# A decoder layer on eight cores: the last group's down projection by sequence, three result norms applied on GpSimd, and new call orders

### What is the reference?

```python
# x: (64, 128, 256) f32; self attention of 16 heads of 64; cross attention of 16 heads of 16 on 4 kv heads
x = _layernorm(x + _L0_attn_ref(x, q_w, q_b, k_w, k_b, v_w, v_b, l_w, l_b))      # softmax over the query axis
x = _layernorm(x + _L0_xattn_ref(x, ctx, ctx, side, mask, Wq, Wk, Wv, Wo, time_bias_weight))
x = _layernorm(x + _L0_ffn_ref(x, W_fc, W_proj))

def _L0_ffn_ref(x, W_fc, W_proj):
    h = jnp.square(jax.nn.relu(jnp.einsum('bsd,fd->bsf', x, W_fc)))   # 1024 hidden
    y = jnp.einsum('bsf,df->bsd', h, W_proj)
    def step(mem, _):
        reset = spike_fn(mem - THRESHOLD)
        mem_new = BETA * mem + y - reset * THRESHOLD
        return (mem_new, spike_fn(mem_new - THRESHOLD))
    _, spks = jax.lax.scan(step, jnp.zeros_like(y), None, length=5)
    return jnp.sum(spks, axis=0) / 5
```

### Which lines change?

Four things are done. In the last group the steps 14 and 15 of the down product are done by sequence: both steps of sequence 0, then both of sequence 1; before, each step did both sequences. `norm_result` of groups 0 to 2 keeps its three small operations on VectorE, and the two `tensor_scalar` that apply the norm go to GpSimd (`result_normed`), with two new waits on `out_ready` where VectorE writes the moments again. VectorE counts three levels of sequence 0 before the first of sequence 1, where it counted two. And the call lists of all five engines are put in another order.

```diff
+            def add_down(c, f, b, first):
+                return add_product3(y_part(c // STEPS, b), [h[:, c % 2, f % 2, b * P:(b + 1) * P] for h in (h_hi, h_lo)],
+                                    [wpj_hi[:, f, :], wpj_lo[:, f, :]], first, f == FT - 1)
...
+            def last_down(c, b):
+                pe.wait_ge(h_ready, c + 1)
+                r = c % STEPS
+                for f in (2 * r, 2 * r + 1):
+                    last = add_down(c, f, b, False)
+                if b:
+                    last.then_inc(y_mm, 1)
+                elif r == STEPS - 1:
+                    last.then_inc(y_first_mm, 1)
...
 # TensorE's list, its end
-            x2_transposed(3); ffn_up(12); ffn_up(13); ffn_up(14); ffn_up(15); ffn_down(12); ffn_down(13); ffn_down(14)
-            ffn_down(15)
+            x2_transposed(3); ffn_up(12); ffn_up(13); ffn_up(14); ffn_up(15); ffn_down(12); ffn_down(13)
+            last_down(14, 0); last_down(15, 0); last_down(14, 1); last_down(15, 1)
...
-            def norm(i, k, r, dst):
+            def norm_root(i, k):
                 base = LN_OPS * k + 1
                 dve.wait_ge(guess_ready[i], k + 1)
...
-                dve.wait_ge(ln_step[i], base + 3)
+
+            def norm(i, k, r, dst):
+                norm_root(i, k)
+                dve.wait_ge(ln_step[i], LN_OPS * (k + 1))
                 for b in range(G):
                     last = dve.tensor_scalar(dst[:, b, :], r[:, b, :], mv[:, i, b, 0:1], rstd[:, i, b:b + 1],
                                              ALU.subtract, ALU.mult)
...
             def norm_result(g):
-                norm(2, g, x2[:, g % X2_BUFS], x2[:, g % X2_BUFS]).then_inc(out_ready, 1)
+                norm_root(2, g)
...
             def last_moments(b):
                 dve.wait_ge(level_counted[b], SPIKE_STEPS)
+                dve.wait_ge(out_ready, GROUPS - 1)
...
             def residual_spikes(g):
                 dve.wait_ge(counted, SPIKE_STEPS * (g + 1))
+                dve.wait_ge(out_ready, g)
                 norm_moments(2, g, x2[:, g % X2_BUFS])
...
 # VectorE's list, its end
-            maxima_x(30); maxima_x(31); square(8); square(9); sums_x(30); sums_x(31); spikes(1); norm_result(0)
-            residual_spikes(1); square(10); square(11); residual_x(3); norm_x(3); norm_result(1); x2_rest(3)
-            spikes(2); square(12); hidden_rest(12); square(13); square(14); hidden_rest(13); residual_spikes(2)
-            hidden_rest(14); square(15); hidden_rest(15); norm_result(2); last_level(0, 0); last_level(0, 1)
-            last_level(1, 0); last_level(0, 2); last_level(1, 1); last_level(0, 3); last_level(1, 2); last_level(0, 4)
-            last_level(1, 3); last_moments(0); last_level(1, 4); last_moments(1); last_norm(0); last_norm(1)
+            square(7); x2_rest(2); maxima_x(29); norm_result(0); sums_x(28); sums_x(29); maxima_x(30); maxima_x(31)
+            square(8); sums_x(30); sums_x(31); spikes(1); square(9); square(10); residual_spikes(1); square(11)
+            residual_x(3); norm_x(3); norm_result(1); x2_rest(3); spikes(2); square(12); hidden_rest(12); square(13)
+            hidden_rest(13); residual_spikes(2); square(14); square(15); hidden_rest(14); hidden_rest(15)
+            norm_result(2); last_level(0, 0); last_level(0, 1); last_level(0, 2); last_level(1, 0); last_level(1, 1)
+            last_level(0, 3); last_level(1, 2); last_level(0, 4); last_level(1, 3); last_moments(0); last_level(1, 4)
+            last_moments(1); last_norm(0); last_norm(1)
...
+            def result_normed(g):
+                r = x2[:, g % X2_BUFS]
+                pool.wait_ge(ln_step[2], LN_OPS * (g + 1))
+                for b in range(G):
+                    last = pool.tensor_scalar(r[:, b, :], r[:, b, :], mv[:, 2, b, 0:1], rstd[:, 2, b:b + 1],
+                                              ALU.subtract, ALU.mult)
+                last.then_inc(out_ready, 1)
...
 # GpSimd's list, its end
-            weights_normed(28); weights_normed(29); h_rest(7); weights_normed(30); weights_normed(31); h_rest(8)
-            h_rest(9); h_rest(10); h_rest(11)
+            weights_normed(26); weights_normed(27); h_rest(7); weights_normed(28); weights_normed(29)
+            weights_normed(30); weights_normed(31); h_rest(8); result_normed(0); h_rest(9); h_rest(10); h_rest(11)
+            result_normed(1); result_normed(2)
...
 # ScalarE's list, its end
-            hidden_part(12); hidden_part(13); relu(14); relu(15); hidden_part(14); hidden_part(15); rsqrt_guess(2, 2)
-            x2_times_steps(3); last_guess_at(0); last_guess_at(1)
+            rsqrt_guess(3, 1); x2_part(3); relu(12); relu(13); hidden_part(12); hidden_part(13); x2_times_steps(3)
+            relu(14); relu(15); rsqrt_guess(2, 2); hidden_part(14); hidden_part(15); last_guess_at(0)
+            last_guess_at(1)
...
 # SyncE's list, its start
-            first_in(); piece(0); piece(1); piece(2); value_bias_in(); piece(3); piece(5); piece(4); piece(6)
-            piece(7); piece(8); piece(10); piece(15); piece(11); piece(9); piece(12); piece(16); constants_in()
+            first_in(); piece(0); piece(1); piece(2); value_bias_in(); piece(3); piece(4); piece(6); piece(5)
+            piece(8); piece(7); piece(12); constants_in(); piece(10); piece(9); mask_in(0); piece(11); piece(13)
...
```

More of the change, by code:

```diff
@@ L340, in queries_stacked @@
                     stack_rows(q_stack[:, r], r, q2_lo, q2_hi, (0, 1, 1), q_stacked[jp])
-            first_in(); piece(0); piece(1); piece(2); value_bias_in(); piece(3); piece(5); piece(4); piece(6)
-            piece(7); piece(8); piece(10); piece(15); piece(11); piece(9); piece(12); piece(16); constants_in()
[L344 to L350, removed]
+            first_in(); piece(0); piece(1); piece(2); value_bias_in(); piece(3); piece(4); piece(6); piece(5)
+            piece(8); piece(7); piece(12); constants_in(); piece(10); piece(9); mask_in(0); piece(11); piece(13)
+            mask_in(1); piece(15); piece(16); x_parts_in(1); side_in(); piece(14); context_in(0); residual_in(0)
+            piece(22); piece(18); piece(21); piece(17); piece(20); x_parts_in(2); piece(19); keys_sent(0)
+            keys_stacked(0); context_in(1); piece(23); residual_in(1); queries_stacked(0, 0); x_parts_in(3)
+            queries_stacked(0, 1); residual_in(2); queries_stacked(1, 1); keys_sent(1); context_in(2); mask_in(3)
+            queries_stacked(1, 0); keys_stacked(1); mask_in(2); keys_sent(2); residual_in(3); context_in(3)
+            keys_stacked(2); queries_stacked(2, 0); keys_sent(3); queries_stacked(2, 1); keys_stacked(3)
+            queries_stacked(3, 0); queries_stacked(3, 1); result_out(0); result_out(1); result_out(2)
+            last_result_out(0); last_result_out(1)
             sp.wait_ge(out_stored[0], 16 * 2)
@@ L614, in ffn_down @@
                         for f in (2 * r, 2 * r + 1):
-                            last = add_down(f, b, f == 0)
-                        if r == STEPS - 1 and b == 0:
-                            last.then_inc(y_first_mm, 1)
+                            last = add_down(c, f, b, f == 0)
                 else:
@@ L620, in ffn_down @@
                         for b in range(G):
-                            last = add_down(f, b, f == 0 and b == 0)
+                            last = add_down(c, f, b, f == 0 and b == 0)
                 last.then_inc(y_mm, 1)
+            def last_down(c, b):
[7 more added lines that the diff above has]
+                    last.then_inc(y_first_mm, 1)
             keep_warm(13); qk_proj(0); qk_proj(1); v_proj(0); scores_self(0); qk_proj(2); qk_proj(3); v_proj(1)
@@ L655, in _ @@
-            ffn_up(10); ffn_down(7); ffn_up(11); weights_T(30); weights_T(31); heads_out(3, 0); weighted_values(14)
+            scores_x(12); v_proj(14); context_self(12); weights_T(10); qk_proj(28); weights_T(11); scores_x(13)
+            ffn_up(0); scores_self(13); weighted_values(4); weighted_values(5); qk_proj(29); attn_out(12); ffn_up(1)
+            weights_T(12); queries(2); scores_x(14); scores_x(15); weights_T(13); ffn_up(2); ffn_down(0); qk_proj(30)
+            weights_T(14); scores_self(14); context_self(13); keys(3); qk_proj(31); attn_out(13); v_proj(15)
@@ new lines, in _ @@
+            scores_x(16); heads_out(1, 0); weights_T(15); scores_x(17); weighted_values(6); weighted_values(7)
+            scores_self(15); context_self(14); heads_out(1, 1); values_and_times(3); weights_T(16); attn_out(14)
+            scores_x(18); scores_x(19); weights_T(17); context_self(15); ffn_down(1); scores_x(20); x2_transposed(1)
+            scores_x(21); weights_T(18); attn_out(15); ffn_up(3); weighted_values(8); weights_T(19); ffn_up(4)
+            weighted_values(9); x1_transposed(3); scores_x(22); scores_x(23); weights_T(20); queries(3); ffn_up(5)
@@ new lines, in _ @@
+            weights_T(21); ffn_down(2); ffn_down(3); weights_T(22); ffn_up(6); weights_T(23); heads_out(2, 0)
```

(71 more changed lines are left out.)

102 lines of the change are left out of this document (11 added, 91 removed).

### Where does the old version spend its time?

How to read it: one execution, slowest core, us unless ns; L and a number is a source line. 1 busy time by engine, 2 the same in 40 slices (tenths; PEclk the granted TensorE clock), 3 DMA queues, 4 the chain that set the end, 5 groups by cost and what they waited for, 6 DMA issues and landing times.

```text
span 255.8 us, 6207 instructions; the slowest of 8 cores (255.1 to 255.8 us)
## 1 busy us (share of the span) xinstructions
PE 241.8 (95%) x2098; PEld 218.0 (85%) x2098; DVE 162.7 (64%) x565; ACT 203.1 (79%) x764; POOL 84.6 (33%) x82
## 2 busy tenths in 40 slices
PE   8989989999999999999999999999999999997970
PEld 8888979899988999888987889989989898887960
DVE  2467435567434784556498825447885877897996
ACT  3599968667859999889699799989998799963531
POOL 7002432112023333413403434616256564653000
PEclk9999999999999999999999999999999999999996
DMA  7976960487133010035605100740014400010021
GB/s 155 301 245 136 295 117 3 60 284 130 23 125 83 3 42 3 0 102 131 145 0 149 39 1 20 172 143 1 3 37 110 103 0 4 0 45 0 3 81 42
DMA packets 12127, 21.32 MB, mean 83 GB/s; under 512 B 1856, under 2 KB 2624, under 8 KB 12096
## 3 DMA queue, kind: packets, MB, share of 16 engines
q1 hardware_dynamic: 12096, 20.93, 31.1%
HBM read 14.63 MB, written 3.15 MB: 69 GB/s over the span
## 4 chain that ended last, share of the span: by engine, by line
PE 77%; DVE 7%; ACT 7%; DMA 3%; issue 3%; POOL 1%; SPq 1%; ACTq 0%; DVEq 0%; POOLq 0%
PE bank_y L368 14%; PE bank_qk L363 13%; PE bank_pt L363 7%; PE bank_scores L447 6%; PE bank_hc L458 6%; PE bank_pt L541 5%; PE bank_hc L363 4%; DMA pT<-in_weights 3%; PE bank_qk L517 3%; PE bank_scores L532 3%; PE bank_qk L379 2%; PE bank_pv L558 2%; PE bank_pv L567 2%; ACT p_sb L761 2%; PE bank_qk L486 2%
## 5 line engine op out<-in xcount | busy, mean ns | idle before, releaser
L1131 POOL TENSOR_TENSOR p_sb<-p_sb,rsum 128x512 f32<-128x512 f32 x32 | 34.5, 1081 | 53.8 <-DVE rsum L974 53.8
L761 ACT ACTIVATE p_sb<-p_sb,negmax 128x128 f32<-128x128 f32 x128 | 49.7, 394 | 1.6 <-DVE negmax L967 1.2
L708 ACT ACTIVATE e_sb<-bank_scores,negmax 128x128 f32<-128x128 f32 x128 | 45.0, 384 | 5.6 <-DVE negmax L899 5.6
L1108 POOL TENSOR_TENSOR vn<-v_sb,rsum 128x512 f32<-128x512 f32 x16 | 18.0, 1124 | 84.8 <-DVE rsum L905 83.9
L967 DVE CUSTOM_DVE_ANT_0 p_sb<-bank_scores,tbias 128x128 f32<-128x128 f32 x128 | 29.1, 286 | 11.4 <-PE bank_scores L532 5.8
L708 ACT ACTIVATION_READ_ACCUMULATOR e_sb<-bank_scores,negmax 128x1 f32 x128 | 28.6, 224 | 0.0
L899 DVE TENSOR_REDUCE negmax<-bank_scores 128x8 f32<-128x1024 f32 x16 | 19.5, 1216 | 8.4 <-PE bank_scores L447 8.4
L761 ACT ACTIVATION_READ_ACCUMULATOR p_sb<-p_sb,negmax 128x1 f32 x128 | 24.5, 192 | 0.0
L768 ACT COPY pT<-bank_pt 128x512 f32<-128x512 f32 x28 | 16.5, 589 | 4.7 <-PE bank_pt L541 4.7
L447 PE MATMUL bank_scores<-q_sb,k_sb 64*128 64x128 f32 x256 | 18.6, 284 | 0.3 <-ACT k_sb L699 0.2
L447 PEld LDWEIGHTS bank_scores<-q_sb,k_sb 64*128 64x128 f32 x256 | 15.6, 187 | 3.8 <-issue 2.4
(11 more groups left out here) (220 smaller groups left out, 724.6 us busy)
## 6 DMA issues: line engine op xcount, KB each, us to landing
k_stack<-k_rows SPq DMA_DIRECT2D x12, 256.0 KB, 4.4
q_stack<-q_hi SPq DMA_DIRECT2D x32, 64.0 KB, 2.0
x<-in_weights SPq DMA_DIRECT2D x6, 256.0 KB, 7.3
pT<-in_weights SPq DMA_DIRECT2D x5, 256.0 KB, 6.1
r_sb<-in_weights SPq DMA_DIRECT2D x5, 256.0 KB, 8.4
h_sb<-in_weights SPq DMA_DIRECT2D x4, 256.0 KB, 9.0
x_res<-in_x SPq DMA_DIRECT2D x4, 256.0 KB, 2.9
c_raw<-in_cT SPq DMA_DIRECT2D x4, 256.0 KB, 3.7
```

Source lines behind the costliest of these rows:

```text
L708: last = act.activation(e_sb[:, s, hh, b, :], SS[:, hh, s * T + b * P:s * T + (b + 1) * P], ACT.Exp, bias=negmax1[:, hh, s, b:b + 1], accu ...
L761: last = act.activation(p_sb[:, j % 2, h, :], p_sb[:, j % 2, h, :], ACT.Exp, scale=-1.0, bias=negmax2[:, j % 2, h:h + 1], accum_out=sums2[ ...
L1108: pool.tensor_tensor(vn[:, :, :].rearrange("p b (h d) -> p b h d", d=HD), v_sb[:, half, :, unit * D:(unit + 1) * D].rearrange("p b (h d) - ...
L1131: pool.tensor_tensor(p_sb[:, j % 2, :, :], p_sb[:, j % 2, :, :], rsum2[:, j % 2, :].unsqueeze(2).to_broadcast([P, REP, P]), ALU.mult)\
```

### What were the times without the change?

| | before |
|---|---|
| time, median of 3 runs | 258.34 us (257.49 to 258.71) |
| profiled execution: time / span of its slowest core | 257.61 / 255.8 us |
| granted clock, cores | 0.990 to 0.994 |
| TensorE busy | 241.8 us (95%) |
| ScalarE busy | 203.1 us (79%) |
| VectorE busy | 162.7 us (64%) |
| GpSimd busy | 84.6 us (33%) |
| chain that ended last | PE 77%, DVE 7%, ACT 7%, DMA 3%, issue 3% |

### What was predicted before the run?

TensorE was taken to bound the kernel, with hardly a gap from 20 to 200 us. Gains of 0.8 and 0.2 us less 0.1 us in the tail took 258.3 to 257.4 us, range 254.9 to 260.0.

### Faster or slower?

The kernel now needs 1.1% more time.

| | before | after |
|---|---|---|
| time, median | 257.91 us (4 runs) | 261.06 us (4 runs, lowest 260.71) |
| ratio | | 1.0106, 95% interval 1.0063 to 1.0148 |
| span of the slowest core in the profile | 255.8 us | 258.9 us |
| spans of the eight cores in the profile | 255.1 to 255.8 us | 257.3 to 258.9 us |
| GpSimd busy | 84.6 us | 91.9 us |

The change made the kernel about 1.1% slower. One of the four runs after fell into a slow state of the chip (287.8 us) and is left out of the ratio; the other three took 260.7 to 261.3 us.

A forecast was written before the change was run, and what follows sets the result against it.

The forecast's parts named there:

- 0.8 us back at the third group's down product: Third group's down product: most of TensorE's 1.0 us wait for the low part of the hidden values returns, 0.8 us.
- the new piece: GpSimd's added norm application ahead of the next split: may keep some of the 1.0 us expected back; no size given.
- The other waits, 0.2 us back: TensorE's other waits at the start and in the middle: 0.2 us expected back.
- The tail, nothing gained and 0.1 us lost: Last group's end: sequence 0 ready no sooner, sequence 1 about 0.7 us later; 0.1 us lost in the sum.
- The way to the other side: Full stretch: new lists delay one engine for another, four stalls of 0.5 to 1 us, about 260.5 us; slower chance 0.22.

### Why was the prediction wrong?

The prediction was 257.4 us, 0.9 us faster, with a range up to 260.0 us; the kernel took 261.06 us against 257.91 us.

**The main cause: new waits that the new call lists bring.** The new norm on GpSimd (0.74 us) and the new tail (0.2 us) are the smaller part. With the first norm moved into a gap of GpSimd, where it cost its stage 0.00 us, the kernel was still 1.06% slower than before (interval 0.76% to 1.35%). The low end of that is 2.0 us, and the tail is only 0.2 us of it. With the three norms back on VectorE and the new lists kept, it was 1.04% slower (0.59% to 1.50%); there VectorE's norm delayed the last group and cost 0.6 us in another place. Three places were seen. First, the second group's key stack: the new order of transfers issues it at 123.8 us instead of 118.2 us, behind a mask and the last query transfers, and TensorE waited for it on two to five of the eight cores, 0.3 to 1.9 us, in each of four executions with that order. In five with the old order (one of them with the new lists of all other engines) it never waited. Where the granted clock fell to 0.5 behind the wait, the core lost up to 3.0 us. Second, about 0.45 us in the rest of the full stretch, alike on all cores: four new waits of 0.15 to 0.4 us, less two old ones of 0.3 and 0.4 us. Third, the first output product waits 0.2 to 2.9 us for a context copy that stands behind weight copies in ScalarE's list. How much of this third is the new lists' own is open. With the copy moved ahead of three weight copies the wait was gone, and the first 57 us were as late (0.69 us at the median core) as in two kernels with the old lists (0.72 and 1.09 us), all against one profile of the kernel before. An estimate from the spans of many executions, less the stages that cost the same on every core, puts the start and the key stack together at 1.1 us on the middle core with the norm in the gap, 0.8 us with the copy moved, and 0.1 us in the old lists. A core that is late at any of these places sets the time, because the metric is the slowest core: in the profile of the change core 2 ended 3.7 us later than before, 2.2 of it from the first 57 us.

**The step that failed first: 0.8 us back at the third group's down product.** The prediction took 1.0 us of TensorE's waits for the low part as lying there, and expected most of it back, because VectorE's norm of 0.74 us stood ahead of the squares. The norm did stand there. But only 0.6 to 0.7 us of the waits lie in this product; 0.3 us lie in the second group's. And these 0.6 to 0.7 us could not come back. With the norm out of the way, the down product of step 10 started 0.45 us sooner, but the one of step 11 started when it did before, and so did all behind it. Step 11's high part waits for the down product of step 9, 0.63 us for the high part and 1.28 us for the low part follow, and in the kernel before that low part ended just as step 10's down product was over. In three runs in which the first norm cost nothing here (back on VectorE and earlier; in a gap of GpSimd; the same with two more changes) the stage took the time of before to 0.03 us on all eight cores: no loss, and no gain. The prediction used this same rule, that a step's high part waits for the down product of two steps earlier, to expect nothing in the tail, and left it out here.

The step also left out what the norm costs on GpSimd. There the two applications took 3.37 us, in front of the split of step 9, whose down product started 0.84 us later, and all eight cores lost 0.72 to 0.78 us in the stage. With only this one call moved into a gap where GpSimd was idle, the stage lost 0.00 us. The prediction had said that the new piece "may keep some of it", with no price. In the old lists the moved norms cost more still: alone they made the kernel 0.9% slower (ratio 1.0087), since VectorE then waited for the first norm ahead of a square that the chain needs, and TensorE for up to 2.6 us.

**The other waits, 0.2 us back.** Nothing came back. The wait of 0.8 us for the transposed input stayed; the one of 1.2 us for the first values was 0.2 us shorter at the median core, and the start was not sooner; the new waits above came to them. That argument looked at the waits that stood in the profile and took a full TensorE as proof that only these could change. A full TensorE has no reserve either: a call that comes late anywhere becomes a new wait.

**The tail, nothing gained and 0.1 us lost.** The mechanism was right. Sequence 0 still waits for the last step's low part, sequence 1 ends 0.6 to 0.7 us later, and the norm that VectorE no longer applies is worth nothing there: the tail lost 0.21 us with the norms on GpSimd and 0.21 us with them back on VectorE. Its size was 0.2 us, and 0.36 us with the down steps alone in the old lists. In the new lists VectorE takes the third group's moments ahead of two squares, and TensorE waits 0.8 us for the low part of step 14. With the down steps by sequence this delays nothing: the last step's matmuls for sequence 0 start 11.95 us behind the last x2 transposed on core 5, and started 11.97 us behind it before. Done step by step it cost 0.5 us.

**The way to the other side** that was named, four stalls of 0.5 to 1 us from misplaced calls and 260.5 us, is in kind what came about, though the stalls that all cores share were 0.15 to 0.4 us, and the long ones, up to 2.1 us in the profile of the change, fell on single cores. It deserved more than 0.22: with all five lists in new order every hand-over between engines was an open bet, and the sum had priced almost only gains.

### What carries over to other kernels?

A kernel whose engines follow fixed lists is one schedule, not five: one list put back into the other schedule cost 15 us here, so test such a change by moving one call, and read the result by stage. Compare the stages core by core, since waits that hang on a transfer fall on single cores and the slowest core is the time. Before a wait is counted as a gain, look at what the next call would wait for once it is gone: here the next step had its own wait for a buffer, which ended at the same moment. Before work is moved to an idle engine, price it with that engine's own durations, and ask what stands behind it in its list: here 2.4 us were free in one gap and cost 0.7 us three calls later.

### What did the hardware show that was not expected?

- Two `tensor_scalar` of 128x256 f32 took 0.74 us on VectorE and 2.43 us on GpSimd, with the first norm moved into a gap of its list. For the split of 128x512 it was 0.69 us against 1.28 us, a factor of 1.9. The Trainium skill's page "GPSIMD Engine Reference" (Performance versus the Vector engine) has a measured ratio of 1.96 for `tensor_tensor`; the split agrees with it, and the `tensor_scalar` was 3.3 times as long.
- In the changed kernel the same two instructions on GpSimd took 3.37 us, with VectorE squaring (two operands read from SBUF) from 227.99 to 229.27 us, inside the second of them. The Trainium skill's page "SBUF — State Buffer" (Who interferes with whom) says that a VectorE instruction with two SBUF inputs contends with a GpSimd instruction that reads SBUF. The trace agrees: the second instruction started at some 228.1 us beside the running squares and took 2.16 us, 0.94 us more than the first one; in the gap, where the next square started only in the last 0.4 us of the norm, both took 1.2 us.
- A wait of 1.3 us on one core, or (with the norms alone moved to GpSimd in the old lists) of 2.6 us on six of eight cores, was followed by a granted clock of 0.5, the lower level, for 2 to 4 us, and then cost twice its own length or 1.4 us more. The same wait of 2.6 us left the clock of cores 2 and 5 at 1.00, and waits of 1.9 us for the key stack on two other cores cost 2.1 us and no more. Whether a wait brings the clock down was not the same on all cores of one execution.
